# Attention stages: when the other projections are placed, which queue joins the maxima, and how changes of tiling are weighed

**Profiler page.** How to read it: one execution, slowest core, us unless ns; L and a number is a source line. 1 busy time by engine, 2 the same in 40 slices (tenths; PEclk the granted TensorE clock), 3 DMA queues, 4 the chain that set the end, 5 groups by cost and what they waited for, 6 DMA issues and landing times. The chain is left out here.

```text
span 1181.5 us, 26604 instructions
## 1 busy us (share of the span) xinstructions
PE 1036.3 (88%) x9866; PEld 757.2 (64%) x9866; DVE 741.4 (63%) x2351; ACT 614.9 (52%) x1200; POOL 189.6 (16%) x373
## 2 busy tenths in 40 slices
PE   3797977999969558999999778899999879999996
PEld 2475834556648347999999544333344469999996
DVE  7897346886263555665565558999982265555543
ACT  2454452577734325455544255777778744545441
POOL 3233423444101000000000113221141000000000
PEclk9898987999989788999999888999999989999998
DMA  4205037110050200000000065010000000000001
GB/s 99 33 2 147 1 113 241 57 32 6 4 148 1 71 1 1 1 1 1 1 2 1 10 203 167 4 56 3 4 5 4 2 1 1 1 1 1 1 1 36
DMA packets 51507, 43.35 MB, mean 37 GB/s; under 512 B 6155, under 2 KB 48632, under 8 KB 51384
## 3 DMA queue, kind: packets, MB, share of 16 engines
q1 hardware_dynamic: 48312, 40.86, 11.6%
q0 software_dynamic: 3072, 0.80, 0.3%
HBM read 26.18 MB, written 14.02 MB: 34 GB/s over the span
## 5 line engine op out<-in xcount | busy, mean ns | idle before, releaser
L1889 DVE SCALAR_TENSOR_TENSOR r_z<-ps,r_comb,r_z 128x128 f32<-128x128 f32 x512 | 159.3, 342 | 170.2 <-issue 136.9
L1664 PEld LDWEIGHTS ps<-e_w,r_ht 128*128 128x128 f32 x2048 | 247.7, 192 | 10.9
L1664 PE MATMUL ps<-e_w,r_ht 128*128 128x128 f32 x2048 | 248.5, 275 | 0.0
L1747 ACT ACTIVATE r_ht<-ps 128x1024 f32<-128x1024 f32 x128 | 129.7, 1023 | 178.1 <-PE ps L1664 176.2
L1664 PE MATMUL ps<-r_xs,e_w 128*128 128x512 f32 x768 | 212.7, 413 | 0.0
L1451 DVE TENSOR_REDUCE cb_mx<-ps 128x2 f32<-128x256 f32 (+2 forms) x192 | 172.7, 952 | 11.2 <-PE ps L1174 9.7
L1664 PEld LDWEIGHTS ps<-r_xs,e_w 128*128 128x128 f32 x768 | 137.8, 193 | 23.5
L1438 ACT ACTIVATE cb_pt<-ps 128x512 f32<-128x512 f32 (+2 forms) x192 | 85.4, 503 | 46.7 <-PE ps L1174 46.0
L1174 PE MATMUL ps<-ks,qs 61*128 61x160 bf16 (+6 forms) x672 | 98.7, 311 | 1.8 <-DVE cb_mx L1451 1.2
L1907 POOL TENSOR_TENSOR x<-x,r_z 128x512 f32<-128x512 f32 x8 | 10.2, 1269 | 549.8 <-DVE r_z L1889 549.8
L1174 PE MATMUL ps<-qs,ks 64*128 64x128 bf16 (+4 forms) x840 | 95.1, 273 | 3.1 <-ACT cb_pt L1438 2.5
(11 more groups left out here) (324 smaller groups left out, 1687.9 us busy)
## 6 DMA issues: line engine op xcount, KB each, us to landing
f_w<-in_L_ffn_w SPq DMA_DIRECT2D x16, 512.0 KB, 7.6
qs<-scratch SPq DMA_DIRECT2D x64, 96.0 KB, 2.4
ks<-scratch SPq DMA_DIRECT2D x64, 96.0 KB, 2.4
scratch<-ab_mixed SPq DMA_DIRECT2D x8, 384.0 KB, 3.2
scratch<-cb_mixed SPq DMA_DIRECT2D x8, 384.0 KB, 3.4
scratch<-ab_mixed SPq DMA_DIRECT2D x8, 256.0 KB, 3.6
scratch<-cb_mixed SPq DMA_DIRECT2D x8, 256.0 KB, 3.4
x<-n_L_attn_a_hidden_states SPq DMA_DIRECT2D x4, 256.0 KB, 4.0
```

The costliest lines, as they stand in the source:

```text
L1664: mm = lambda o, l, r, a=True, z=True: pe.matmul(o, l, r, start=a, stop=z)
L1747: act.activation(ht[:, k % HBUF, :, :], ps[:, 2 * (k % 2):2 * (k % 2) + 2, :], ACT.Silu).then_inc(h_ready, 1)
L1889: dve.scalar_tensor_tensor(z[:, ti, :], ps[:, 4 + k % 2, P * i:P * i + P], comb[:, n % 2, i, e // EG, e % EG:e % EG + 1], z[:, ti, :], ALU ...
```

**Timings so far.**

- Median of 3 runs: 1185.79 us (1184.51 to 1186.12)
- Profiled execution, its own time: 1183.25 us
- Its span: 1181.5 us
- Mean granted TensorE clock: 0.946
- TensorE (PE) busy: 1036.3 us, 88%
- VectorE (DVE) busy: 741.4 us, 63%
- ScalarE (ACT) busy: 614.9 us, 52%
- GpSimd (POOL) busy: 189.6 us, 16%

**Reference program.**

```python
def _attend(q, k, v, mask):                       # L0_attn_b
    scores = jnp.einsum('bhqd,bhkd->bhqk', q, k) * HEAD_DIM ** (-0.5)
    scores = jnp.where(mask[None, None], -jnp.inf, scores)
    w = jax.nn.softmax(scores, axis=-1)
    return jnp.einsum('bhqk,bhkd->bhqd', w, v)
...
scores = jnp.einsum('bhqd,bhkd->bhqk', q * scale, k) + bias    # L1_attn_b
attn_weights = jax.nn.softmax(scores, axis=-1)
attn_output = jnp.einsum('bhqk,bhkd->bqhd', attn_weights, v)
...
x = x + _L0_attn_b_ref(_layernorm(x, axis=-1), ...)
x = x + _L1_attn_b_ref(_layernorm(x, axis=-1), ...)
```

**Modification.**

`Plan` gets a set of preferences for each of the two stages, counts TensorE's steps that start before 20 us of the plan at 1.6 times their cost, adds `FOR_SWITCH` to a step that changes TensorE's tiling (0 for the windowed stage, 180 for the causal one), and places the projections of half 1 only behind the last subtraction of half 0, and those of half 2 only when two steps for VectorE are placed. The joining of the maxima to the stacks moves from GpSimd to SyncE for the 12 later chunks (`k >= NG`), with a semaphore of its own; GpSimd then waits for its store alone. SyncE's loads of the last two stacks are put among the joins.

```diff
--- before.py
+++ after.py
@@ -739,10 +739,15 @@
     HOP, MATMUL_END, OP_END, SWITCH = 110, 165, 90, 90
     STORE, LOAD, LAND = 660, 450, 2400
     SPLIT = 384
-    FOR_MAX, FOR_EXP, FOR_LATE, FOR_PV, WINDOW = -1000, -550, -400, (-2500, -2000, -300, 3500, 3500, 3500, 3500, 3500), 100
-    TURN = 8200
-
-    def __init__(self, chunks, is_win, max_units, exp_steps):
+
+
+
+    WINDOWED = (-1700, -1450, -1000, (-6100, -4100, -500, -100, 4500, 5900, 4300, -100), 860, 0)
+    CAUSAL = (-1400, -1150, -500, (-4300, -1100, 5300, 700, 4300, 4700, 3100, -3700), 880, 180)
+    TURN, SLOW_UNTIL = 8200, 20000
+
+    def __init__(self, chunks, is_win, max_units, exp_steps, preferences):
+        self.FOR_MAX, self.FOR_EXP, self.FOR_LATE, self.FOR_PV, self.FOR_SWITCH, self.WINDOW = preferences
         self.chunks, self.is_win = chunks, is_win
         self.units = [u for k in range(len(chunks)) for u in max_units(k)]
         self.steps = [st for k in range(len(chunks)) for st in exp_steps(k)]
@@ -779,6 +784,8 @@
 
     def on_pe(self, ready, tiled, cost):
         start = max(self.pe + (self.SWITCH if tiled != self.tiled else 0), ready)
+        if start < self.SLOW_UNTIL:
+            cost *= 1.6
         self.tiled, self.pe = tiled, start + cost
         return start + cost + self.MATMUL_END + self.HOP
 
@@ -832,6 +839,8 @@
                                (("sub", hx, 1), (("sub", hx, 0),)), (("v", hx), (("xt", hx),))):
                 before = (what[0], hx - 1) + what[2:]
                 if what in done or any(n not in done for n in need) or (hx and before not in done):
+                    continue
+                if what == ("proj", 1) and ("sub", 0, 1) not in done or what == ("proj", 2) and self.n_a < 2:
                     continue
                 if what[0] == "xt":
                     ready = max(self.free(single)[0], 3400 + 1150 * (hx + 1))
@@ -880,7 +889,8 @@
             spare = sum(at < 1e12 for at in self.pt_at)
             options.append((ready, self.pe + self.FOR_PV[min(spare, 7)], ("pv",)))
         start = max(self.pe, min(o[0] for o in options))
-        ready, _, what = min((o for o in options if o[0] <= start + self.WINDOW), key=lambda o: o[1])
+        alike = lambda o: (o[2][0] in ("unit", "exp")) == self.tiled
+        ready, _, what = min((o for o in options if o[0] <= start + self.WINDOW), key=lambda o: o[1] + (0 if alike(o) else self.FOR_SWITCH))
         self.place(ready, what)
 
     def close_chunk(self, u):
@@ -1069,7 +1079,7 @@
         stored = [s(f"stored{hx}") for hx in range(NC)]
         v_full, v_ready = s("v_full"), s("v_ready")
         stacked = [[s(f"stacked{half}_{r}") for r in range(RING)] for half in range(2)]
-        max_stored, max_stacked = s("max_stored"), s("max_stacked")
+        max_stored, max_stacked, max_joined = s("max_stored"), s("max_stacked"), s("max_joined")
         a_full, a_used, mx_merged, max_step = s("a_full"), s("a_used"), s("mx_merged"), s("max_step")
         scored, exped, pv_done, o_kept = s("scored"), s("exped"), s("pv_done"), s("o_kept")
         tat_full, att_ready = s("tat_full"), s("att_ready")
@@ -1094,7 +1104,7 @@
                 return [("win", k, i) for i in range(4 * c, 4 * c + 4)]
             return [("all", k, kb, pair) for kb in range(4 * c + 4) for pair in range(2)]
 
-        plan = Plan(chunks, is_win, max_units, exp_steps)
+        plan = Plan(chunks, is_win, max_units, exp_steps, Plan.WINDOWED if windowed else Plan.CAUSAL)
         use_of, out_of, last_step = plan.use_of, plan.out_of, plan.last_step
         dens = {}
         last_use = [use_of[max_units(k)[-2]] for k in range(len(chunks))]
@@ -1104,6 +1114,14 @@
         cols = lambda half: slice(BANK * half, BANK * half + BANK)
         rows_of = lambda odd, k: slice(HALF * odd, HALF * odd + k)
         block = ctx.enter_context(nc.Block())
+
+        def join_maxima(engine, k, done):
+            gi, b, gr, c = chunks[k]
+            engine.wait_ge(max_stored, 16 * k + 16)
+            by_head = scratch_max[k].rearrange("r (h o i) q -> o r h (i q)", o=2, i=4)
+            for odd in range(2):
+                at = HALF * odd + ROW_MAX
+                engine.dma_start(qs[at:at + 3, gi % RING, :, cols(c)], by_head[odd]).then_inc(done, 16)
 
         @block.sync
         def _(sp):
@@ -1134,11 +1152,19 @@
                 stack(gi, 1)
             store(2)
             store(3)
-            for gi in range(NG, 2 * NG):
-                if gi >= RING:
-                    sp.wait_ge(scored, 2 * last_step[gi - RING] + 2)
+            for gi in range(NG, RING):
                 stack(gi, 0)
                 stack(gi, 1)
+            for k in range(NG, len(chunks)):
+                if 2 * NG <= k < 2 * NG + 2 * NG - RING:
+                    gi = RING + k - 2 * NG
+                    sp.wait_ge(scored, 2 * last_step[gi - RING] + 2)
+                    stack(gi, 0)
+                    stack(gi, 1)
+                if k > NG:
+                    sp.wait_ge(max_joined, 32 * (k - NG))
+                join_maxima(sp, k, max_joined)
+            sp.wait_ge(max_joined, 32 * (len(chunks) - NG))
 
         @block.gpsimd
         def _(pool):
@@ -1150,7 +1176,7 @@
             for k, (gi, b, gr, c) in enumerate(chunks):
                 pool.wait_ge(a_used, use_of["turn", k] + 1)
                 if k:
-                    pool.wait_ge(max_stacked, 32 * k)
+                    pool.wait_ge(max_stored, 16 * k)
                 pool.tensor_copy(np3[:, k % 2, 0, :], top[:, k % 2, :]).then_inc(max_step, 1)
                 pool.wait_ge(max_step, 5 * k + 1)
                 pool.tensor_tensor(nr[:, :], top[:, k % 2, :], np3[:, k % 2, 0, :], ALU.subtract).then_inc(max_step, 1)
@@ -1162,12 +1188,12 @@
                 pool.tensor_copy(np3[:, k % 2, 2, :], nr[:, :]).then_inc(max_step, 1)
                 pool.wait_ge(max_step, 5 * k + 5)
                 pool.dma_start(scratch_max[k].rearrange("r p q -> p r q"), np3[:, k % 2, :, :]).then_inc(max_stored, 16)
-                pool.wait_ge(max_stored, 16 * k + 16)
-                by_head = scratch_max[k].rearrange("r (h o i) q -> o r h (i q)", o=2, i=4)
-                for odd in range(2):
-                    at = HALF * odd + ROW_MAX
-                    pool.dma_start(qs[at:at + 3, gi % RING, :, cols(c)], by_head[odd]).then_inc(max_stacked, 16)
-            pool.wait_ge(max_stacked, 32 * len(chunks))
+                if k < NG:
+                    if k:
+                        pool.wait_ge(max_stacked, 32 * k)
+                    join_maxima(pool, k, max_stacked)
+            pool.wait_ge(max_stacked, 32 * NG)
+            pool.wait_ge(max_stored, 16 * len(chunks))
 
         @block.tensor
         def _(pe):
@@ -1283,7 +1309,10 @@
                 gi, b, gr, c = chunks[k]
                 r = gi % RING
                 stack_ready(k)
-                pe.wait_ge(max_stacked, 32 * k + 32)
+                if k < NG:
+                    pe.wait_ge(max_stacked, 32 * k + 32)
+                else:
+                    pe.wait_ge(max_joined, 32 * (k - NG) + 32)
                 if st[0] == "win":
                     i = st[2]
                     w = 2 * P + (2 * WINDOW if i else 0)
```

**Predicted.** It took a chain to bound each attention stage's start and VectorE the causal stretch from 720 to 860 us. Terms: 5 - 1.5 + 1.5 + 3 = 8 us less, giving 1178 us, range 1169 to 1187.

**Effect.** The kernel now needs 1.5% less time.

The kernel with the change takes 1168.2 us (median of 4 runs, 1166.28 to 1169.36), the kernel before 1185.95 us (4 runs, 1184.51 to 1186.2). The ratio is 0.9851, 95% interval 0.9834 to 0.9868: 17.75 us or 1.5% less.

What follows compares the result with a forecast made beforehand.

Steps and rivals of the forecast that it cites:

- That half 0's parts, stores and stack come earlier, by 2 to 3 us: Start of both attention stages: putting half 1's projections behind brings the first stack forward 2 to 3 us; minus 5 us for both.
- That this is the whole gain of the start, and that the later projections would cost 1.5 us for both stages: Both stage starts: 5 us gained, less about 1.5 us as TensorE idles awaiting stacks and meets following work at lower clock.
- That VectorE limits the stretch behind it: Causal stage, 720 to 860 us: VectorE limits, busy 134.33 of 140 us; later projections move into this stretch.
- That the new order takes 3 us out of the causal body: Causal stage, 720 to 940 us: TensorE idles 13.5 us, VectorE bounds the first 140 us; 3 us less taken.
- That the new order, with a price on changes of tiling, gives 3 us in the causal stage and none in the windowed one: Both attention stages: new order with a price on tiling changes saves 3 us in the causal stage, none in the windowed.
- That the order would fill the windowed stage's start, 1.5 us there: Windowed stage's start, first half of the batch: 5.2 us wait for the maxima's transfer; only the order can fill it, 1.5 us.
- That the joins on SyncE are worth nothing: Late in the attention stages: SyncE's join for batch 1 removes no wait that TensorE shows; zero.
- The strongest way to slower: Full stretch: late parts of halves 2 and 3 push in work, VectorE starves, 1190 us; slower by over 0.2%: chance 0.15.

**Why the prediction was right in direction and too small.**

The main cause of the 17.4 us less between the two profiled executions is the new order of work in the causal attention stage, which takes 263.7 us in place of 278.1. The other stage that changed, the windowed one, takes 178.4 in place of 183.0, and the remainder of the kernel 1.7 us more. Of the causal stage's 14.4 us, 6.8 come because VectorE's first row-maximum reduction starts 17.4 us into the stage and not 24.2, and 7.4 because 54.0 us follow the last reduction, not 61.4. Between the two the stage is as long as it was, 192.3 and 192.5 us. The first comes half from an earlier first stack (3.5 us) and half from work on halves 2 and 3 that no longer stands on TensorE ahead of the first maxima (3.4 us). These are measured places, each from one trace of either kernel. Which line of the change is behind each was not measured.

The forecast was 8 us less in all: 4.75 in the causal stage and 3.25 in the windowed one. It missed the causal stage by 9.7 us, 5.1 in its start and 4.6 in what follows.

- **That half 0's parts, stores and stack come earlier, by 2 to 3 us: right, a little low.** The first stack is issued 3.5 us earlier in the causal stage, 13.3 us into it and not 16.8, and 2.75 us earlier in the windowed one.
- **That this is the whole gain of the start, and that the later projections would cost 1.5 us for both stages: wrong, and this is the step that failed.** The forecast took the stack's arrival as what the first maxima wait for. TensorE took its work in the order listed, and before the change the list held, ahead of the first maxima, the projections and subtractions of halves 2 and 3. They began at the moment when the first stack's load was issued, and the first unit came 7.1 us behind it; after, it follows 3.7 us behind. The diff has a condition for just this (half 2's projections wait until two steps for VectorE are placed), and the timeline shows the block; in the causal stage the new preferences and the dearer first 20 us order it so even without the condition. I booked the moved work as a cost of low clock and idle time. It was as large a gain as the earlier stack, 3.4 us beside 3.5: the start is worth 6.8 us in the causal stage where 1.75 us of net gain per stage were forecast. In the windowed stage the first reduction is 5.5 us earlier.
- **That VectorE limits the stretch behind it: right, and it should have been used more.** VectorE is busy 93% before and 94% after, from first to last reduction, and the stretch kept its length to 0.2 us. Whatever starts it earlier ends it earlier by the same amount. I used the fact only to say that moved work is free there.
- **That the new order takes 3 us out of the causal body: right in kind, low in size.** TensorE's idle time between the reductions fell by 5.5 us (18.3 to 12.8), mostly waits for VectorE's reductions (10.5 to 5.8). But as VectorE limits there, this did not shorten the stretch; it let TensorE do more before the last reduction, and 50.3 us of busy time follow in place of 55.9. The part behind the last reduction, 7.4 us shorter, had no term of its own: the 3 us were taken from idle time from 720 to 940 us as one stretch, though its first part is limited by VectorE and its last by TensorE, where less work and fewer changes of tiling count as much as less idle time.
- **That the new order, with a price on changes of tiling, gives 3 us in the causal stage and none in the windowed one: the nothing was wrong, the rest is in part shown.** Both plans have the price (880 and 860). The causal plan (the order that `Plan` writes out) makes 312 changes where it made 320, but behind the last reduction, where TensorE limits, 57 and not 79. The windowed plan makes 148 and not 184, and there TensorE's busy time fell by 5.6 us for as many matmuls. At about 0.1 us a change, an estimate from the timeline (0.28 us from mixing matmuls to those of the other tiling, 0.18 to the next of their own), that is some 2 us of the causal stage's end and 3.6 us of the windowed stage. No run has the price alone.
- **That the order would fill the windowed stage's start, 1.5 us there: right in kind, low in size, and offset.** TensorE's waits for the maxima's transfer fell from 6.3 to 2.0 us in that stage, but a new wait of 4.3 us came. The stage gained 4.6 us where my terms for it made 3.25.
- **That the joins on SyncE are worth nothing: wrong in the windowed stage, where they cost a wait.** TensorE waits 4.34 us there, until 240.00 us, for a stack of the second batch. The place for it was free at 225.08 us, but SyncE stood at the joins until 233.27 and began those loads 0.10 us later; before, the loads began 0.05 us after the place came free. SyncE issued in its queue's order, so a join that waited held the loads behind it. What the joins cost or bring in total was not measured.
- **The strongest way to slower,** in which the parts of halves 2 and 3 starve VectorE later, did not come: VectorE's share did not fall (93% before, 94% after).

The range, 9 us to either side, was too narrow below, as every term was sized from the one wait or stretch that I looked at. The windowed stage's sum came near (3.25 us forecast, 4.6 measured) by luck: the first reduction came 5.5 us earlier where 1.75 were forecast, and neither the 5.6 us less busy time on TensorE nor the new wait of 4.3 us was in the forecast.

**What to carry to other kernels.**

Where one engine limits a long stretch, ask when its first instruction can start and follow the queue of the engine that feeds it, not only the data: what its queue lists ahead is on the path, even when the data are there (3.4 us here). Cut a stage at the limiting engine's first and last instruction before giving prices: the stretch between them moves as a block, and what the feeder gets done inside it shortens the tail. Count a quantity such as changes of tiling by stretch, not over the stage: 320 to 312 looked like nothing, and was 79 to 57 where it counts. Moving small transfers to another queue also puts their waits in front of what that queue carried already (8.3 us here).

**What the runs showed of the hardware.**

In the causal stage of the kernel before, the granted clock was 0.50 from 700 to 716 us, with TensorE busy 11.36 of 16 us. It had been 1.00 until 699 us, and from 695 to 700 us TensorE was busy 2.65 of 5 us, as it waited for VectorE's reductions to free banks. The clock rose again at 716 us, after 2 us without a gap. At 0.50 two score matmuls of 512 columns took 0.64 us together, where two took 0.40 at full clock, and VectorE, which they feed, was busy 83% of the 16 us and about 94% in the rest of the stretch between the reductions. So the clock fell after TensorE had been held up by the engine that it feeds, and from then on it fed that engine more slowly; after the change it fell likewise behind 3 us with TensorE busy 1.23 (695 to 698 us). That the clock is why VectorE's share was lower there was not isolated: its first maxima at full clock, from 684 to 697 us after the change, have it busy only 75%, with projections between them. After the change the slow stretch still appears, at 0.54 from 697 to 708 us.

A change from the tiling of the mixing matmuls to that of the mask and score matmuls cost TensorE about 0.1 us, an estimate from one place of the timeline before: 0.28 us from the start of a pair of mixing matmuls (192 columns) to the start of the mask matmuls of the other tiling, 0.18 us to the next pair of its own.
